# Second expert layer of a routed feed-forward as three products of float16 parts

## What was changed

Each float32 operand of `g_down` is written as a sum of a high and a low float16 part, and the product as hi x hi + hi x lo + lo x hi: 24 float16 matmuls of 128x128 by 256 columns for a block in place of 8 in float32. The parts of w2 are made on the chip: during the last 81 cross steps all of w1 and w2 is loaded once in pieces of 2 MB into a part of `w1e` that is free by then (16 MB), VectorE takes the largest magnitude of each 1024-column piece (32 `seen` chores), a transpose and a matmul spread them over the partitions, and powers of two are worked out for each expert. Then 16 `parted` chores scale and split the 8 w2 matrices (two of the four 2 MB pieces of w2 are loaded a second time, 4 MB) and store the parts to the DRAM tensor `w2_parts` (8 MB). The first half of w1 is loaded to its final place after the last part, not behind the last self attention item. The later load of w2 into `arena` reads `w2_parts`, as many bytes as before. In each block VectorE splits the output of Gelu (`h_parts`, two instructions of 128x1024), and its bias add also multiplies by the power of two that undoes the scaling.

```diff
+W_PIECE = 1024
+W_LOADS = [("w1", 0, 0), ("w1", 0, 4), ("w1", 1, 0), ("w1", 1, 4)] + [("w2", None, e) for e in (0, 2, 4, 6, 0, 2)]
+W_SEEN = 8
+W_TOP = 13
+LEAST_TOP = 2.0 ** -60
+N_TOPS = 2 * E + 2 * E + E
+
+
+def chores():
+
+    free = [k for k in range(125, 206) if k % MT not in (1, 2, 3)]
+    seen = [("seen", n) for n in range(4 * W_SEEN)]
+    parted = [("parted", n) for n in range(2 * E)]
+    todo = {}
+    for k, item in zip(free, seen + [("bias", 0)]):
+        todo[k] = item
+    last = max(todo)
+    turned, spread = [k for k in free if k > last][1:5:3]
+    for k, item in zip([k for k in free if k > spread + 1], parted):
+        todo[k] = item
+    assert len(todo) == 1 + len(seen) + len(parted)
+    return todo, turned, spread
...
+        w2_parts = nc.dram_tensor("w2_parts", [E, P, 2, NF * D], F16, kind="Internal").ap()
...
-        w2e = arena[:, :].rearrange("p (e n) -> p e n", e=E)
+        w2h = arena[:, :].bitcast(F16)
+        w2e = w2h.rearrange("p (e n) -> p e n", e=E)
+        tops, tops_d, tops_e, top_t = (arena[:, P0 + c:P0 + c + n] for c, n in ((8704, N_TOPS), (8744, N_TOPS), (8784, 2 * E), (8800, 1)))
+        w_in = [w1e[:, 4096 * b:4096 * b + 4096] for b in range(2)]
+        w_out = [pbuf[:, 2 + b, :].bitcast(F16).rearrange("p (j n) -> p j n", j=2) for b in range(2)]
+        h_hl = [pbuf[:, 1 - b, :].bitcast(F16).rearrange("p (j f n) -> p j f n", j=2, f=NF) for b in range(2)]
...
+        def parted(n):
+            e = (4, 6, 0, 2)[n // 4] + n % 4 // 2
+            return e, n % 2
...
+            def expert_weights(n):
+                kind, kd, e = W_LOADS[n]
+                dst = w_in[n % 2]
+                if kind == "w1":
+                    sp.dma_start(dst.rearrange("p (e f) -> p e f", e=4), a["w1"][e:e + 4, kd * P:kd * P + P, :].rearrange("e p f -> p e f")).then_inc(w_ld[n % 2], 16)
+                else:
+                    for b in range(2):
+                        sp.dma_start(dst[:, 2048 * b:2048 * b + 2048].rearrange("p (f n) -> p f n", f=NF),
+                                     a["w2"][e + b].rearrange("(f p) n -> p f n", f=NF)).then_inc(w_ld[n % 2], 16)
+
+            def parts_out(n):
+                e, half = parted(n)
+                sp.wait_ge(w_parts, n + 1)
+                sp.dma_start(w2_parts[e][:, :, half * W_PIECE:half * W_PIECE + W_PIECE], w_out[n % 2]).then_inc(w_kept[n % 2], 16)
...
+                if c == NQ - 1:
+                    sp.wait_ge(*made(("ss", NQ - 1, NT - 1)))
+                    expert_weights(0)
+                    expert_weights(1)
+                    for n in (2, 3):
+                        sp.wait_ge(w_seen, 4 * (n - 1))
+                        expert_weights(n)
...
             sp.wait_ge(b2_added, 1)
             sp.dma_start(res_keep.rearrange("(t p) n -> p t n", p=P), res[:, :, :]).then_inc(res_kept, 16)
-            sp.wait_ge(*made(("sv", NQ - 1, S_PAIRS - 1)))
+            for n in range(4, W_SEEN):
+                sp.wait_ge(w_seen, 4 * (n - 1))
+                expert_weights(n)
+            for n in range(2 * E):
+                parts_out(n)
+                if n in (3, 7):
+                    expert_weights(W_SEEN + n // 4)
             w1(0)
...
             def w2(e):
-                sp.dma_start(w2e[:, e, :].rearrange("p (f n) -> p f n", f=NF),
-                             a["w2"][e].rearrange("(f p) n -> p f n", f=NF)).then_inc(ld_w2e, 16)
-
+                sp.dma_start(w2e[:, e, :], w2_parts[e].rearrange("p j n -> p (j n)")).then_inc(ld_w2e, 16)
+
+            for b in range(2):
+                sp.wait_ge(w_kept[b], 16 * E)
             for e in range(E - 1):
                 w2(e)
...
+                elif kind == "wt":
+                    pe.wait_ge(w_seen, 4 * W_SEEN + 1)
+                    mm = pe.transpose(psum[0:N_TOPS, b, 0:P], tops[:, :], ident[:, :])
+                elif kind == "wb":
+                    pe.wait_ge(w_spread, 1)
+                    mm = pe.matmul(bank(b, N_TOPS), ones[0:N_TOPS, :], tops_d[0:N_TOPS, :], start=True, stop=True)
...
             def g_down(b, j):
                 e = expert(b)
-                pe.wait_ge(g_act, b + 1)
+                pe.wait_ge(g_hp, b + 1)
                 if not (isinstance(b, int) and b < 2):
                     pe.wait_ge(g_sum, b - 1)
                 for f in range(NF):
-                    mm = pe.matmul(bank(down_bank[j], D), hT[j][:, f, :], arena[:, ds(e * (NF * D) + f * D, D)], start=(f == 0), stop=(f == NF - 1))
+                    for n, (hp, wp) in enumerate(((0, 0), (0, 1), (1, 0))):
+                        mm = pe.matmul(bank(down_bank[j], D), h_hl[j][:, hp, f, :], w2h[:, ds(e * (2 * NF * D) + wp * NF * D + f * D, D)],
+                                       start=(f == 0 and n == 0), stop=(f == NF - 1 and n == 2))
                 mm.then_inc(g_y, 1)
...
             def gelu(b, j):
                 act.wait_ge(g_h, b + 1)
                 if not (isinstance(b, int) and b < 2):
-                    act.wait_ge(g_y, b - 1)
+                    act.wait_ge(g_hp, b - 1)
...
             def chunk_norm(q, signal, before_third=None, ch=ch):
+                if q == AHEAD - 1:
+                    for b in range(2):
+                        dve.wait_ge(w_kept[b], 16 * E)
...
+                elif kind == "wt":
+                    dve.wait_ge(*made(item))
+                    dve.tensor_reduce(top_t[0:N_TOPS, :], psum[0:N_TOPS, side_bank(item), 0:P], AX.X, ALU.max).then_inc(side_read[spot[item][0]], 1)
+                    dve.wait_ge(*read(item))
+                    dve.tensor_scalar(tops_d[0:N_TOPS, :], ident[0:N_TOPS, 0:N_TOPS], top_t[0:N_TOPS, 0:1], None, ALU.mult).then_inc(w_spread, 1)
+                elif kind == "wb":
+                    dve.wait_ge(*made(item))
+                    expert_scales(item)
...
+            def chore(kind, n):
+                if kind == "bias":
+                    dve.wait_ge(ld_small, 48)
+                    dve.tensor_reduce(tops[:, 4 * E:5 * E], b1x[:, :, 0:NF], AX.X, ALU.max, apply_absolute_value=True).then_inc(w_seen, 1)
+                elif kind == "seen":
+                    job, part = n // 4, n % 4
+                    of, kd, e = W_LOADS[job]
+                    col = 2 * (e + part) + kd if of == "w1" else 2 * E + 2 * (e + part // 2) + part % 2
+                    dve.wait_ge(w_ld[job % 2], w_landed(job))
+                    dve.tensor_reduce(tops[:, col:col + 1], w_in[job % 2][:, W_PIECE * part:W_PIECE * part + W_PIECE], AX.X, ALU.max,
+                                      apply_absolute_value=True).then_inc(w_seen, 1)
+                else:
+                    e, half = parted(n)
+                    job = W_SEEN - 2 + n // 4
+                    src, (hi, lo) = w_in[job % 2][:, W_PIECE * (n % 4):W_PIECE * (n % 4) + W_PIECE], (w_out[n % 2][:, j] for j in range(2))
+                    scale = w_scale[:, E + e:E + e + 1]
+                    dve.wait_ge(w_ld[job % 2], w_landed(job))
+                    dve.wait_ge(w_scaled, 1)
+                    if n >= 2:
+                        dve.wait_ge(w_kept[n % 2], 16 * (n // 2))
+                    dve.tensor_scalar(hi, src, scale, None, ALU.mult).then_inc(w_hi, 1)
+                    dve.wait_ge(w_hi, n + 1)
+                    dve.scalar_tensor_tensor(out=lo, in0=src, scalar=scale, in1=hi, op0=ALU.mult, op1=ALU.subtract).then_inc(w_parts, 1)
+
+            def w_landed(job):
+                return sum(16 if W_LOADS[n][0] == "w1" else 32 for n in range(job % 2, job + 1, 2))
+
...
@@ -1468,6 +1599,8 @@
                     dve.tensor_copy(oT, psum[:, O_CROSS, :]).then_inc(c_evac, 1)
                 for item in steps[k]:
                     side(item)
+                if k in todo:
+                    chore(*todo[k])
...
@@ -1622,8 +1755,21 @@
                 if not (isinstance(b, int) and b < 2):
                     dve.wait_ge(g_h, b - 1)
                     dve.wait_ge(g_act, b - 1)
+                    dve.wait_ge(g_hp, b - 1)
                 dve.tensor_copy(w1s[j], w1v[:, :, ds(e * F, F)]).then_inc(g_w, 1)
-                dve.tensor_copy(b1b[j], b1c[:, ds(e * NF, NF)]).then_inc(g_b1, 1)
+                dve.tensor_copy(b1b[j], b1x[:, ds(e, 1), :].rearrange("p e n -> p (e n)")).then_inc(g_b1, 1)
+
+            def h_parts(b, j):
+
+                scale, whole = b1b[j][:, NF:NF + 1], hT[j].rearrange("p f n -> p (f n)")
+                hi, lo = (h_hl[j][:, part].rearrange("p f n -> p (f n)") for part in range(2))
+                dve.wait_ge(g_act, b + 1)
+                dve.wait_ge(g_b1, b + 1)
+                if not (isinstance(b, int) and b < 2):
+                    dve.wait_ge(g_y, b - 1)
+                dve.tensor_scalar(hi, whole, scale, None, ALU.mult).then_inc(g_hi, 1)
+                dve.wait_ge(g_hi, b + 1)
+                dve.scalar_tensor_tensor(out=lo, in0=whole, scalar=scale, in1=hi, op0=ALU.mult, op1=ALU.subtract).then_inc(g_hp, 1)
 
             dve.wait_ge(r_blk, 1)
```

(42 more changed lines are left out.)

## The computation

```python
def _L0_ffn_ref(x, W1, b1, W2, b2, Wr, br):
    B, S, D, F, E = (4, 512, 256, 1024, 8)
...
    logits = x @ Wr + br
    idx = jnp.argmax(logits, axis=-1)
    probs = jax.nn.softmax(logits, axis=-1)
    gates = jnp.take_along_axis(probs, idx[..., None], axis=-1)[..., 0]
...
    for ei in range(e):
        h = jax.nn.gelu(xf @ W1[ei] + b1[ei], approximate=False)
        y = h @ W2[ei] + b2[ei]
        mask = (idxf == ei).astype(xf.dtype)
        out = out + y * (gf * mask)[:, None]
```

## The kernel as it stood

| | before |
|---|---|
| median of 3 runs | 880.41 us (876.75 to 881.28) |
| profiled execution, its own time | 876.23 us |
| span of the profile | 874.4 us |
| mean granted TensorE clock | 0.969 |
| busy: TensorE matmul, ScalarE, VectorE, GpSimd | 92%, 64%, 35%, 13% |
| DMA traffic | 53.96 MB |

### Profiler output for the unedited kernel

The page is one execution under the profiler, slowest core; times in us unless marked ns, Lnnn a source line. Parts: engine busy times, 40 slices in busy tenths (PEclk is TensorE's granted clock), DMA queues, the critical chain, the costliest instruction groups (busy, mean ns, idle before and its releaser), DMA issues. The chain is left out here.

```text
span 874.4 us, 13162 instructions
## 1 busy us (share of the span) xinstructions
PE 802.5 (92%) x4815; PEld 378.3 (43%) x4841; DVE 308.0 (35%) x786; ACT 563.1 (64%) x817; POOL 117.6 (13%) x93
## 2 busy tenths in 40 slices
PE   4999998899999999999999999999959379999995
PEld 2555543222222222222222232232337279999995
DVE  6936785321211342122252013121131843333332
ACT  1888323689899987989889888889722123333332
POOL 0233920000000000000021000000000023333332
PEclk9999999999999999999999999999979679999998
DMA  9000126550000000300003900000039921111110
GB/s 269 7 0 1 76 39 106 179 97 1 1 1 1 1 1 28 70 1 1 1 1 55 330 1 1 2 1 1 1 106 368 324 70 55 45 54 51 52 49 22
DMA packets 34520, 53.96 MB, mean 62 GB/s; under 512 B 3228, under 2 KB 26912, under 8 KB 34336
## 3 DMA queue, kind: packets, MB, share of 16 engines
q1 hardware_dynamic: 29632, 40.15, 16.7%
q0 software_dynamic: 3696, 12.46, 4.3%
q10 hardware_dynamic: 1136, 0.60, 0.3%
HBM read 37.33 MB, written 16.52 MB: 62 GB/s over the span
## 5 line engine op out<-in xcount | busy, mean ns | idle before, releaser
L1155 ACT ACTIVATE arena<-psum 128x1024 f32<-128x1024 f32 (+1 forms) x416 | 391.8, 1040 | 44.3 <-PE psum L792 44.2
L806 PE MATMUL psum<-arena,vbuf 128*17 128x512 f32 (+1 forms) x1664 | 219.3, 599 | 2.3 <-DVE w1e L1468 1.2
L792 PE MATMUL psum<-w1e,arena 64*128 64x512 f16 (+1 forms) x832 | 130.7, 384 | 4.6 <-ACT arena L1155 2.0
L1221 ACT ACTIVATE pbuf<-psum,duo 128x128 f32<-128x128 f32 x176 | 47.9, 384 | 103.6 <-PE psum L963 103.6
L792 PEld LDWEIGHTS psum<-w1e,arena 64*128 64x128 f16 (+1 forms) x832 | 29.5, 95 | 147.8 <-ACT arena L1155 95.2
L650 PE MATMUL psum<-w1e 128*128 128x512 f16 (+1 forms) x359 | 89.5, 380 | 3.7 <-DVE duo L1370 1.3
L963 PEld LDWEIGHTS psum<-vbuf,duo 128*128 128x128 f32 x704 | 84.3, 197 | 1.0
L963 PE MATMUL psum<-vbuf,duo 128*128 128x128 f32 x704 | 84.6, 280 | 0.0
L973 PE MATMUL psum<-arena,pbuf 128*128 x336 | 76.0, 379 | 0.0
L973 PEld LDWEIGHTS psum<-arena,pbuf 128*128 128x128 f32 x336 | 62.2, 190 | 7.6
L650 PEld LDWEIGHTS psum<-w1e 128*128 128x128 f16 (+1 forms) x384 | 34.7, 98 | 67.9 <-issue 25.8
(11 more groups left out here) (236 smaller groups left out, 736.2 us busy)
## 6 DMA issues: line engine op xcount, KB each, us to landing
w1e<-in_w SPq DMA_DIRECT2D x2, 4096.0 KB, 19.6
arena<-in_w SPq DMA_DIRECT2D x8, 1024.0 KB, 13.0
w1e<-q_parts SPq DMA_DIRECT2D x32, 128.0 KB, 4.8
arena<-k_parts SPq DMA_DIRECT2D x32, 100.1 KB, 6.6
res<-in_x SPq DMA_DIRECT2D x4, 512.0 KB, 12.4
q_parts<-duo SPq DMA_DIRECT2D x8, 256.0 KB, 2.3
q_whole<-duo SPq DMA_DIRECT2D x4, 512.0 KB, 7.0
res_keep<-res SPq DMA_DIRECT2D x1, 2048.0 KB, 13.5
```

What stands on the lines that cost most here:

```text
L792: mm = pe.matmul(bank(2 * (i % 3) + e, QC, n), kst[half, HP * g + hf, t * P:t * P + n], qst[c % 2][half, HP * g + hf, :], start=True, stop ...
L806: mm = pe.matmul(psum[32 * h:32 * h + VW, O_CROSS, :], vx[0:n, t, hh * VW:(hh + 1) * VW], p_x[(2 * k + h // 2) % 6][0:n, (h % 2) * QC:(h % ...
L1155: act.activation(p_x[i % 6][0:n, :], psum[0:n, 2 * (i % 3):2 * (i % 3) + 2, :].rearrange("p b n -> p (b n)"), ACT.Exp, scale=SCORE).then_i ...
L1221: ins = act.activation(hT[j][:, f, :], psum[:, 2 * j + f // 4, (f % 4) * P:(f % 4) * P + P], ACT.Gelu, bias=b1b[j][:, f:f + 1])
```

## On the chip

New time over old: 1.021, so slower.

The changed kernel took 896.84 us (median of 4 runs, 896.64 to 898.41) against 878.66 us (4 runs, 876.75 to 881.28) for the kernel before: a ratio of 1.021 with a 95% interval of 1.018 to 1.025, 18 us slower where 13 us faster (880.4 to 867) were forecast.

A forecast was written before the change was run, and what follows sets the result against it. TensorE was taken to set the pace in the expert blocks. 880.4 - 17.2 (float16 product) + 2 (VectorE in the blocks) + 2 (cross steps) gave 867 us, range 859 to 878 us.

The forecast's parts named there:

- The float16 product: Expert blocks: 24 float16 matmuls take about 2.8 us for 3.62, 0.82 us less per block, 17.2 us over 21 blocks.
- VectorE in the blocks: Expert blocks: the split adds 1.33 and 0.65 us, VectorE works some 5.5 of 6.4 us; cost 0.1 us each, 2 in all.
- The cross steps: Last 81 of 208 steps: chores add about 70 us on VectorE; 2 us lost around steps 186 to 194.
- fit in sum: Cross steps: about 70 us of chores fit beside VectorE's 10.91 us of work in 60.
- The waits for stores: Cross steps: a parted chore waits for the store two before it; a 512 KB store took 7.0 us.
- strongest way to the other side: Stores pace parted chores, some 20 us; VectorE's chain holds blocks at 7 us or more; about 888 us; slower given 0.07.
- The queue: Cross steps: part stores share a queue with 2 MB loads, so the bank copy behind nine chores may come late.
- Before the blocks nothing changes: Ahead of the expert blocks, after the cross steps' 2 us: no change in time claimed.

## Looking back

### Why the prediction was wrong

**The main cause.** The chores that make the float16 parts of w2 on VectorE stand in its order ahead of the copy that frees TensorE's output bank, which comes once in 13 cross steps. In three of the last units of 13 steps the chores and the DMA they wait for were longer than the time that VectorE had idle: TensorE waited 2.80, 7.08 and 12.37 us for the copy (22.3 us). In a fourth it waited 3.4 us for ScalarE, which in turn waited for two small stores that SyncE had issued late, behind a 2 MB load for the chores. Behind each of the four waits TensorE ran for some us at a granted clock of 0.50. The cross steps grew by 30.8 us; the expert blocks gave back 13.8. With the float16 product alone, no chores and none of their loads, the kernel took 868.2 us against 879.7, and the last bank copy stood at 642.65 us, as before (642.12).

**The float16 product: right.** Forecast was 24 matmuls of 0.117 us, 2.8 us in place of 3.62; measured 2.78 to 2.84 us. That the weight loads hide and that 256 column passes cost the same in either type came out as read from the up product.

**VectorE in the blocks: nearly right.** The split of the Gelu output was put at 0.65 + 1.33 us and took 0.77 + 1.28. VectorE worked 4.8 us of each block, not 5.5 (91.2 us busy of the 126 from 754 to 880 us), and it cost TensorE little. A block takes 6.58 us in the mean where 6.5 was forecast (7.245 before); the stage gained 13.8 us against the forecast of 15.2.

**The cross steps: the step that failed.** The prediction took 2 us lost there; measured were 30.8. It held that 70 us of chores "fit in sum" beside the 10.91 us in 60 that VectorE worked before. The sum was right (69.6 us of work), but the room counts unit by unit, as the copy comes once in 13 steps. Before the change VectorE was idle 3.6 us ahead of the copy at step 131, 2.7 ahead of the one at 183 and 16.2 ahead of the one at 196. The prediction named the last of these places, nine chores in nine steps, and sized it within its 2 us without reckoning it; the others it put at nothing. Nine chores of 2.0 us with 10.1 us of waits for stores, 28.4 us, stand ahead of the copy at 196: 28.4 - 16.2 = 12.2 us, against 12.4 measured. At 131 six chores took 6.8 us against 3.6 of room, and TensorE waited 2.8 us. Both could have been bounded from the profile before: nine chores of 2 us each need 18 us without any wait for a store, and 31.5 at the 3.5 us each that the prediction named as the pace of the stores, which is 2 to 15 us more than the room; six of 1.2 us each are 3.6 us too long. The Trainium skill, "TensorE: Matmul & The Clock Gate", under "Architectural detail: the array is 16× 32×32, not 1× 128×128", says that the queues of ScalarE and VectorE are strictly first in, first out; the trace agrees: TensorE's last product for that copy ended at 627.04 us (625.99 + 1.05), yet the copy started only at 639.16, as the last chore ahead of it came to its end (637.96 + 1.28 = 639.24 us), and with three chores moved behind it TensorE's wait fell from 12.37 to 5.06 us.

**The waits for stores: named, but put into the unlikely case.** The prediction said that a chore that splits w2 waits for the store two before it, and used this for its strongest way to the other side, some 20 us. That is in part what happened: there were 16.5 us of such waits. Its size for one store was too high, 7.0 us as read from another store of 512 KB; alone these took 3.0 us, and 7.0 to 9.3 only where they met a 2 MB load. Without the waits, all work and traffic kept, the cross steps ended 15.5 us earlier and the kernel took 878.8 us. With the chores' work cut to a sixteenth of the columns and the waits kept they ended 15.5 us earlier as well, and the kernel took 881.4 us. So neither the work nor the waits is the cause alone; they stand one behind the other ahead of the same copy. With three of the nine chores moved behind it, work and traffic kept, TensorE's wait there fell by 7.3 us and the cross steps ended 6.3 us earlier. What the strongest other side had wrong was the second half, blocks of 7 us; the blocks kept their gain.

**The queue: half right.** The prediction blamed a queue that also carries 2 MB loads. The long waits (5.6 and 6.0 us) are indeed those where a store meets such a load, but with the two loads issued by GpSimd on its own queue they were 6.1 and 6.0 us and the time 897.1 us. The Trainium skill, "DMA: Bandwidth & Descriptors", under "Issuing engines are not separate DMA queues", says that DMAs of all issuing engines run on the same 16 DMA engines and interleave; that agrees. The order of issue does count where a wait stands in it: with two 256 KB stores issued ahead of a 2 MB load instead of behind it they went out 2.9 us sooner after their data were ready and landed in 2.3 us instead of 8.9, and the wait of 3.4 us vanished from the trace (that of the execution of 891.9 us); the median (895.4 us, 891.9 to 896.4) was too scattered to show a gain.

**"Before the blocks nothing changes": not decided by the change.** The stretch from the end of the cross steps to the first up product was 59.5 us before and 63.0 after. In the six other kernels, in which it has the same code as after but for two short VectorE instructions in one, it was 58.5, 58.5, 62.6, 63.2, 63.5 and 63.6 us: 62.6 with no chores at all, 58.5 with all the chores and the loads on another queue. What it goes with is the granted clock of TensorE. In the 10 us that start 20 us behind the end of the cross steps TensorE was busy throughout in all eight kernels; the clock was 0.83 in the three of 58.5 to 59.5 us and 0.51 to 0.56 in the five of 62.6 to 63.6. Nearly that stretch in the kernel without chores, then in the one with the loads on another queue:

```profile
667.00:677.00 10.00, 10.00 (x40) 9.11 (x40) 2.22 (x9) 0.36 (x1) 0.00 (x0) 0.52 1.02 422
```

```profile
699.00:709.00 10.00, 10.00 (x62) 9.14 (x62) 2.22 (x9) 1.07 (x2) 0.00 (x0) 0.83 1.02 420
```

What decides between the two stays open; the 3.5 us can't be put down to the change.

### What to carry to other kernels

- Before work is put "beside" a pipeline on an engine that also frees its buffers, find each such release in the trace, take the idle time ahead of it, and compare it with what is placed there, waits included. A busy share of 18% over the stage said nothing about the 3 us ahead of one copy. Moving three of nine chores behind one copy took 7.3 us off the wait for it.
- Work that waits for a DMA is a poor filler ahead of a release: its length is not its own. Where a double buffer's store may meet a large load, put the work behind the release; more slots may do as well, which was not tried, and another issuing engine didn't help here.
- Look at what stands between a small urgent store and its issue, not only at the traffic: 2.9 us went because the issuing engine waited for a chore first.
- An idle stretch of TensorE costs more than its length: here the cross steps lost 4.6 us on top of 25.7 us of waits, at least 2.3 of them in matmuls at a lower clock.

### What the runs showed of the hardware

- A 512 KB store landed 3.0 us after its issue when alone and 7.0 to 9.3 us where it met a 2 MB load; VectorE waited up to 6 us for it, whether the load came from SyncE's or GpSimd's queue. Two 256 KB stores landed in 2.3 us alone and 8.9 with such a load.
- Behind waits of 2.8, 7.1 and 12.4 us the granted clock of TensorE was 0.50 (1.2 GHz) at first, and eight matmuls took 1.66, 1.91 and 1.91 us in place of 1.05; then it was 1.00 (2.4 GHz) again.
- The 29.4 MB of added traffic (83.33 - 53.96) did not make the instructions of the other engines longer: the exponentials took 1037 ns in the mean (1040 before) and the value matmuls 608 (599 before), the latter with the slow ones behind the waits among them.
